# The second half's top-k search of an audio tower moves from the first two turns into a loop over turns 3 to 11

**Profile.** The page is one execution under the profiler, slowest core; times in us unless marked ns, Lnnn a source line. Parts: engine busy times, 40 slices in busy tenths (PEclk is TensorE's granted clock), DMA queues, the critical chain, the costliest instruction groups (busy, mean ns, idle before and its releaser), DMA issues.

```text
span 2533.4 us, 46757 instructions
## 1 busy us (share of the span) xinstructions
PE 2202.2 (87%) x16830; PEld 1269.0 (50%) x16830; DVE 1720.4 (68%) x3462; ACT 1232.2 (49%) x1850; POOL 1568.3 (62%) x1834
## 2 busy tenths in 40 slices
PE   8757999999999999999999999999999999997863
PEld 5424555555555555555555555555555555554542
DVE  1676677777676677777777777667777777764553
ACT  6413555555545555555555554555555555554320
POOL 2156676666666667677766666666767776621657
PEclk9869999999999999999999999999999999999977
DMA  9205511111111110111111111111011111113442
GB/s 215 68 18 145 165 45 44 44 44 44 44 44 44 44 32 25 29 42 42 42 41 41 41 41 40 40 39 31 22 25 38 39 39 39 39 33 69 111 93 47
DMA packets 139156, 134.72 MB, mean 53 GB/s; under 512 B 16829, under 2 KB 133929, under 8 KB 137190
## 3 DMA queue, kind: packets, MB, share of 16 engines
q1 hardware_dynamic: 123494, 123.43, 19.4%
q0 software_dynamic: 15616, 10.69, 1.6%
HBM read 100.91 MB, written 42.07 MB: 56 GB/s over the span
## 4 chain that ended last, share of the span: by engine, by line
PE 46%; DVE 30%; ACT 9%; issue 7%; POOL 2%; DMA 1%; DVEq 0%; POOLq 0%; SPq 0%
DVE nmax L1590 10%; PE ps L1013 6%; PE ps L926 4%; PE ps L879 4%; PE ps L945 4%; PE ps L861 3%; PE ps L914 3%; PE ps L1007 3%; PE ps L894 2%; PE ps L989 2%; PE ps L1080 2%; PE ps L980 2%; PE ps L955 2%; ACT probt L1279 2%; PE ps L852 2%
## 5 line engine op out<-in xcount | busy, mean ns | idle before, releaser
L768 POOL TENSOR_SCALAR pick<-kept_iota,place 125x150 f32<-125x150 f32 x1488 | 1259.9, 865 | 106.0 <-PE ps L879 106.0
L798 POOL DMA_INDIRECT slots<-rows,slot x90 | 120.8, 1342 | 539.9 <-DVE slot L1865 471.4
L1590 DVE TENSOR_REDUCE nmax<-ps 100x4 f32<-100x1500 f32 x192 | 328.6, 1711 | 46.6 <-PE ps L894 46.6
L1279 ACT ACTIVATE probt<-ps 125x1200 f32<-125x1200 f32 x192 | 224.0, 1167 | 124.8 <-PE ps L917 120.4
L989 PE MATMUL ps<-cen,f1w 128*128 128x375 f32 x512 | 192.8, 498 | 23.0 <-DVE cen L1654 21.0
L894 PE MATMUL ps<-kt,bq 32*100 32x375 f32 x1536 | 173.5, 521 | 43.1 <-DVE nmax L1590 42.5
L1319 ACT ACTIVATE ff<-ps,vec 128x750 f32<-128x750 f32 x128 | 112.9, 882 | 147.5 <-PE ps L989 147.3
L827 POOL DMA_INDIRECT out<-pick,xc x128 | 130.1, 1016 | 82.8 <-DVE pick L1893 46.7
L998 PE MATMUL ps<-ff,f2c 128*128 128x375 f32 x512 | 171.7, 477 | 0.0
L914 PE MATMUL ps<-bq,kt 32*125 32x300 f32 x1536 | 158.2, 473 | 11.7 <-ACT probt L1279 10.6
L989 PEld LDWEIGHTS ps<-cen,f1w 128*128 128x128 f32 x512 | 89.7, 190 | 119.4 <-DVE cen L1654 41.5
(11 more groups left out here) (312 smaller groups left out, 4545.9 us busy)
## 6 DMA issues: line engine op xcount, KB each, us to landing
spread<-place_scratch SPq DMA_DIRECT2D x64, 585.9 KB
spread<-place_scratch SPq DMA_DIRECT2D x64, 293.0 KB
slots<-empty SPq DMA_DIRECT2D x8, 1950.0 KB, 21.8
probt<-slots SPq DMA_DIRECT2D x16, 975.0 KB
p_xin<-in_x SPq DMA_DIRECT2D x32, 336.0 KB
xin<-in_x SPq DMA_DIRECT2D x32, 336.0 KB
out<-rows SPq DMA_DIRECT2D x32, 187.5 KB
out<-pick,xc POOLq DMA_INDIRECT x128
```

What stands on the lines that cost most here:

```text
L768: last = pool.tensor_scalar(pick[:, c, KTOP * h:KTOP * h + KTOP], kept_iota[0:LC, :], place[:, c, h:h + 1], None, ALU.is_equal)
L1279: act.activation(probt[:, c, :, :], ps[0:LC, 0:NP, 0:PQ], ACT.Exp).then_inc(sA["prob_ready"], 1)
L1590: dve.tensor_reduce(nmax[:, n, m, :], ps[0:QC, 0:NP, 0:LH], AX.X, ALU.max, negate=True)\
```

**Starting point.**

- median of 3 runs: 2543.53 us (2534.05 to 2544.21)
- profiled execution, its own time: 2535.23 us
- its span: 2533.4 us
- TensorE (PE) busy: 2202.2 us, 87%
- VectorE (DVE) busy: 1720.4 us, 68%
- GpSimd (POOL) busy: 1568.3 us, 62%
- ScalarE (ACT) busy: 1232.2 us, 49%
- chain of waits that ended last: PE 46%, DVE 30%, ACT 9%, issue 7%

**Task.**

```python
k_top = max(1, int(L * TOP_FRAC))                # 150 of 750
q = split_heads(x @ q_w + q_b)
q_norm = jnp.sum(q * q, axis=-1)
_, top_idx = jax.lax.top_k(q_norm, k_top)
mask = jnp.zeros((B, H, L), bool).at[bi, hi, top_idx].set(True)
q = q * mask[..., None]
scores = jnp.einsum('bhld,bhmd->bhlm', q, k) * scale
probs = jax.nn.softmax(scores, axis=-1)
attn = jnp.einsum('bhlm,bhmd->bhld', probs, v)
...
h = _L0_tok_ref(x, ...)                          # attention, feed-forward, convolution, pooling
h = h + _L0_attn_ref(_layernorm(h, axis=-1), ...)  # selective scan
h = h + _L0_ffn_ref(_layernorm(h, axis=-1), ...)   # experts
```

**Modification.** The search of the late rows is taken out of turns 0 and 1. The loop over turns 3 to 30 becomes two: one over turns 3 to 11 whose turns hold two rounds each (one after the copy of the places, one ahead of the scan's output), and one over turns 14 to 30 without; turns 12 and 13 are written out. The rest of the search and the ranking stand at the end of turn 12, behind the residual; TensorE's transposes and ScalarE's copy open turn 13, where the ranks are also stored. The 8 found values and the mask get memory of their own or that of `late`, in place of tiles of stage C.

```diff
-    l_top8 = hn[:, 0:8]
-    l_mask = xs_sz[:, :, :].rearrange("p n t -> p (n t)")
+    l_top8 = sb("l_top8", [128, 8])
...
+    LATE = 3 + KTOP // 8 // 2
+
     def turns(turn, eng):
...
-        with eng.Fori(3, B - 1) as i:
+        with eng.Fori(3, LATE) as i:
+            turn(i, i - 1, i - 2, search=True)
+        turn(LATE, LATE - 1, LATE - 2)
+        turn(LATE + 1, LATE, LATE - 1)
+        with eng.Fori(LATE + 2, B - 1) as i:
             turn(i, i - 1, i - 2)
...
-                if isinstance(a, int) and a == 1:
+                if isinstance(a, int) and a == LATE + 1:
                     store_late()
+                    sp.wait_ge(s_ps, 32)
...
-                if isinstance(a, int) and a == 1:
+                if isinstance(a, int) and a == LATE + 1:
                     pe.wait_ge(s_k[1], 3)
+                    pe.wait_ge(sC["rows_ready"], a - 2)
+                    pe.wait_ge(sC["base_ready"], a - 2)
                     for c in range(NL):
                         last = pe.transpose(ps[0:LC, 6 + c // 4, 128 * (c % 4):128 * (c % 4) + 128],
                                             l_rank[:, LC * c:LC * c + LC], ident[:, :])
...
             def c_center(c, k):
                 if k == 0:
                     pe.wait_ge(sB["h_ready"], c + 1)
-                    if not later(c):
+                    if isinstance(c, int) and c == LATE - 1:
                         pe.wait_ge(s_tc, 2)
...
                 Z, Y = dense(c), dense(c) and c > ND
+                if A: turn_late(a)
                 if Y: turn_own(c - 1)
...
                 if A: attend_out(a)
-                if A: turn_late(a)
...
+                if A: copy_late(a)
                 if C: c_square(c, 0)
...
                 if A: attention_out(a)
-                if A: copy_late(a)
...
             def find(i):
-                if i > 0:
-                    dve.wait_ge(s_r[1], i)
+
+                dve.wait_ge(s_r[1], i + 1)
+                if not isinstance(i, int):
+                    dve.sem_inc(sA["dve_seen"], 1)
                 dve.max(l_top8[:, :], late[:, :]).then_inc(s_m[1], 1)
...
-            def select(a, turn, first, end):
-
-                if isinstance(a, int) and a == turn:
-                    for i in range(first, end):
-                        find(i)
-                        remove(i)
+            def select(a, k):
+
+                find(2 * a + (k - 6))
+                remove(2 * a + (k - 6))
...
                 if A and more: copy_places(a + 1)
+                if search: select(a, 0)
                 if C: block_in(c)
...
-                if A: select(a, 0, 0, 1)
-                if A: select(a, 1, 15, 16)
                 if A: row_max(a, 1)
...
                 if A: max_parts(a, asteps)
-                if A: select(a, 0, 5, 6)
                 if C: decays(c, csteps)
                 if C: decays2(c, csteps)
-                if A: rank_late(a)
...
                 if A: spread_kept(a, 0)
                 if Z: slots_step(1)
+                if search: select(a, 1)
                 if C: scan_out(c, csteps)
...
-                if A: select(a, 0, 6, 12)
                 if A: head_rows(a, asteps)
                 if A: head_parts(a, asteps)
-                if A: select(a, 0, 12, 15)
...
                 if A: residual(a)
+                if A: rank_late(a)
+                if A: late_copied(a)
```

More of the change, by code:

```diff
@@ L623, in layers @@
         nrow_done nrow_ready st_done prob_ready av_done att_ready att_turned z_ready z_parts place_loaded
-        spread_ready spread_done heads_ready out_done ao_ready x_kept res_ready a_dve pool_seen""")
+        spread_ready spread_done heads_ready out_done ao_ready x_kept res_ready a_dve pool_seen dve_seen""")
     sA.update(x_loaded=v["s_x"], zeroed=v["s_zero"])
@@ L733, in load_expert, with turn @@
                       .then_inc(loaded[e % NE], 16)
-            def turn(a, b, c, more=True):
-                if isinstance(a, int) and a == 2:
-                    sp.wait_ge(s_ps, 32)
+            def turn(a, b, c, more=True, search=False):
                 if a is not None and more:
@@ L1511, in remove @@
                 dve.wait_ge(s_m[1], i + 1)
+                if not isinstance(i, int):
+                    dve.sem_inc(sA["dve_seen"], 1)
                 dve.match_replace(late[:, :], l_top8[:, :], late[:, :], -1.0).then_inc(s_r[1], 1)
-            def select(a, turn, first, end):
-                if isinstance(a, int) and a == turn:
-                    for i in range(first, end):
-                        find(i)
-                        remove(i)
+            def select(a, k):
+                find(2 * a + (k - 6))
+                remove(2 * a + (k - 6))
             def rank_late(a):
-                if isinstance(a, int) and a == 1:
+                if isinstance(a, int) and a == LATE:
                     find(FULL)
@@ L1528, in rank_late, with late_copied @@
                     dve.match_replace(late[:, :], l_top8[:, :], late[:, :], -1.0).then_inc(s_r[1], 1)
-                    dve.wait_ge(s_r[1], FULL + 1)
-                    dve.tensor_scalar(l_mask[:, :], late[:, :], 0.0, None, ALU.is_lt).then_inc(s_k[1], 1)
+                    dve.wait_ge(s_r[1], FULL + 2)
+                    dve.tensor_scalar(late[:, :], late[:, :], 0.0, None, ALU.is_lt).then_inc(s_k[1], 1)
                     dve.wait_ge(s_k[1], 1)
-                    dve.tensor_tensor_scan(l_rank[:, :], l_mask[:, :], l_mask[:, :], 0.0, ALU.add, ALU.max)\
+                    dve.tensor_tensor_scan(l_rank[:, :], late[:, :], late[:, :], 0.0, ALU.add, ALU.max)\
                        .then_inc(s_k[1], 1)
                     dve.wait_ge(s_k[1], 2)
-                    dve.tensor_tensor(l_rank[:, :], l_rank[:, :], l_mask[:, :], ALU.mult).then_inc(s_k[1], 1)
+                    dve.tensor_tensor(l_rank[:, :], l_rank[:, :], late[:, :], ALU.mult).then_inc(s_k[1], 1)
                     dve.wait_ge(s_k[1], 3)
                     dve.tensor_copy(l_rank16[:, :], l_rank[:, :]).then_inc(s_p16, 1)
+            def late_copied(a):
+                if isinstance(a, int) and a == LATE + 1:
+                    dve.wait_ge(s_tc, 2)
             def first_picks():
@@ L1548, in copy_places @@
             def copy_places(a):
-                if isinstance(a, int) and a == 3:
-                    dve.wait_ge(s_tc, 2)
                 if later(NL * a):
@@ L1931, in turn @@
                 if Bb: normed(b, 1, "ln1_g", "ln1_b", bsteps)
-                if A: select(a, 0, 0, 1)
-                if A: select(a, 1, 15, 16)
                 if A: row_max(a, 1)
                 if C: depthwise(c, csteps)
-                if A: select(a, 0, 1, 2)
-                if A: select(a, 1, 16, 17)
                 if A: row_max(a, 2)
@@ L1941, in turn @@
                 if C: silus(c, csteps)
-                if A: select(a, 0, 2, 3)
-                if A: select(a, 1, 17, 18)
                 if A: row_max(a, 3)
@@ L1947, in turn @@
                 if C: softplus(c, csteps)
-                if A: select(a, 0, 3, 4)
                 if A: row_max(a, 4)
@@ L1951, in turn @@
                 if C: softplus2(c, csteps)
-                if A: select(a, 0, 4, 5)
                 if A: row_max(a, 5)
@@ L1993, in turn @@
                         steps.end()
+            dve.sem_inc(s_r[1], 1)
             copy_places(0)
```

**After the run.** The edit hardly moved the run time (+0.20%).

| | before | changed |
|---|---|---|
| median of 20 runs | 2539.02 us (2534.05 to 2544.86) | 2545.43 us (2541.18 to 2547.88) |
| profiled execution, its span | 2533.4 us | 2539.5 us |
| TensorE (PE) busy | 2202.2 us | 2202.2 us |
| VectorE (DVE) busy | 1720.4 us | 1719.4 us |

The ratio to the kernel before is 1.0020, with a 95% interval of 1.0014 to 1.0027: 3.6 to 6.9 us slower. Measured again beside a repeat of the kernel before, the changed kernel took 2547.18 us against 2539.63, ratio 1.0034 (1.0021 to 1.0048).

What follows compares the result with a forecast made beforehand. Taking the turn as a chain alternating between TensorE and VectorE, where rounds count only if TensorE waits, it summed -5.4 + 1.5 + 9.4 + 2 = +7.5 us and predicted 2550 us, 2538 to 2561; faster 0.07, same 0.71, slower 0.22.

Steps and rivals of the forecast that it cites:

- The forecast hold at turn 13: Start of turn 13: TensorE stands about 9.4 us for the ranking, the transposes (0.8 us) and a copy (1.1 us).
- a lower clock: Turn 13 after the long stop: half a chance of some 4 to 5 us, entered as 2 us.
- the sum: All terms together: -5.4 + 1.5 + 9.4 + 2 = +7.5 us, 0.3%, slower.
- The gain of the first turns: Turns 0 and 1 without search: 5.4 us less, from 1.3 in turn 0, 2.7 and 1.4 in turn 1.
- the forecast part: Scores of turn 0: about 3.4 us a step against 3.5 without the round, counted as 1.3 us gained.
- The rounds in the turns: Nine turns lose 0.1 to 0.3 us each at the round ahead of the scan's output: 1.5 us added.
- The way to slower: Turn 13 at 1.2 GHz for a dozen microseconds, rounds costing 0.3 us each: near 2559 us; slower had 0.22.
- The way to faster: Turn 0 keeps 2.4 GHz once its gaps shrink, giving some 14 us: near 2537 us; faster had 0.07.

**Why the prediction was right or wrong.**

The kernel became slower by 3.6 to 6.9 us of 2539, and the main cause is the start of turn 13: TensorE, which works in a fixed order, had the transposes of the ranks as its first work there, and the ranking that they need had only begun on VectorE behind the residual. TensorE stood 7.61 us, and the stretch from turn 12 to turn 13 took 81.12 us instead of 68.54. With the ranking spread over VectorE's waits in turn 12, and all else of the change kept, that stretch took 69.73 us and the kernel ran at 0.998 of the one before (0.997 to 0.999) instead of 1.002.

**The forecast hold at turn 13 was right in kind and nearly in size.** I had 9.4 us for the stop with the transposes and the copy, and half a chance of 4 to 5 us for a lower clock, together 11.4; the trace shows 12.58, and 12.06 in a second one. Set beside the kernel with the spread ranking, the 12.58 us are 7.77 of waiting for the ranks, 1.19 for the transposes and the copy at full clock, and 3.63 for the lower clock (3.07 in the second trace). So the stop cost 8.96 us, not 9.4, and the clock nearer to the 4 to 5 us than to the 2 that went into the sum. The terms written beside the 9.4 make only 7.9 (6.0 for the ranking, 0.8, 1.1), and the prediction does not say what the other 1.5 us are. It took the residual to end about when TensorE starts the next turn; in the trace the ranking began 1.81 us after the end of the output product (1005.73 against 1003.92), as the residual waits for ScalarE first. The Trainium skill, on the page "TensorE: Matmul & The Clock Gate" in the section "HAM oscillation — how this bites in real kernels", describes such a thing: TensorE that waits between bursts falls back to the lower clock and starts the next burst cold. The trace agrees: after the stop of 7.61 us the keys took 2.71 us against 1.50 a turn earlier, and the granted clock of the stretch is 0.92 between neighbours at 1.00.

**The gain of the first turns was a little smaller, and not where I put it.** Predicted 5.4 us, measured 4.28, and 3.41 in a second trace of the changed kernel. Turn 0 gave 3.08 us, not 1.3. Its scores gave the forecast part, 1.23 us from their first block to the products behind them, at 3.43 us a step. The rest is the clock: the attention product took 4.95 us instead of 5.99 and the products that spread the heads 3.06 instead of 5.74, while the gather of the kept queries came slower (4.90 us against 3.23). Turn 1 gave 1.20 us, not the 4.1 of its waits and of the transposes at its end. Both waits went (1.99 and 1.17 us became none and 0.39) and the keys came 1.4 us closer behind the output product, but the clock fell for a while in turn 1, whose granted mean is 0.90 instead of 0.95: a feed-forward product took 2.87 us instead of 1.53, the convolution 4.13 instead of 3.31. In five traces without the search in the first three turns these took 202.96 to 204.12 us, in three with it 207.24 to 208.97; turn 0 alone varied between 66.27 and 68.94 us in those five.

**The rounds in the turns cost nothing.** Predicted 1.5 us for nine turns, because the round ahead of the scan's output should take a little longer than the wait of 1.89 us that it fills. Six of the nine turns took 68.51 or 68.52 us, against 68.53 before, and with the ranking spread over waits all nine together took 616.78 us, as before. The 0.61 us that these turns took more in the first trace, and the 1.70 in the second, are three and seven turns longer by 0.24 us at one VectorE instruction; with the loop split and no round in it, six of the nine were longer in the same way.

**The step that failed was the weighing of the sum.** I had +7.5 us, and set it aside as lying "inside the scatter of the times before (2534 to 2544)", so that no difference was the likeliest outcome in my words. Single runs scatter by that much; the ratio of twenty runs to twenty is known to 0.0007 either way, and a sum of 7.5 us in 2540 is 0.003. The sum said slower, and slower it was: 1.0020, and 1.0034 in the second measurement, around the 1.003 forecast. The median of three from which I started, 2543.53 us, was also 4.5 us above the median of twenty, 2539.02; from that one my sum gives 2546.5 us against 2545.43 measured.

**That the sum came so close to the measured times is in part luck.** Its errors went both ways: the gain of the first turns was 1.1 to 2 us too large and the rounds 1.5 us, the lower clock 1.1 to 1.6 us too small, and the split of the loop had no term at all, though single turns are longer in each of the seven traces with a split loop and none is in the one without (in the two traces of the changed kernel 8 and 17 of 26, 1.6 and 4.1 us together). By stretches these two traces lie 9.85 and 12.69 us above the one of the kernel before, which was of a run 3.8 us under its median (2535.23 against 2539.02 us); the medians differ by 6.4 and 7.6.

**The way to slower that I named** had the clock down for a dozen microseconds. In the trace that nearly came: over the 10.1 us from 1011.5 to 1021.6 the granted clock was 0.58, and that is the 3.63 us. **The way to faster** needed turn 0 at 2.4 GHz in its scores; they stayed at half clock from the third block on.

Left open: loops split in two, with nothing else changed, took 1.0013 of the kernel before (1.0003 to 1.0022) and in a second measurement 1.0005 (0.9995 to 1.0014). A part of up to some microseconds may be the split's; it is not what mainly tells the changed kernel from the one before, since the changed kernel measured beside the second took 6.4 us more.

**What to carry to other kernels.**

Work moved out of a crowded stretch paid here only when its last step, the hand-over, moved into a wait as well: 18 search rounds cost nothing in the loop, and one ranking of 5.75 us, placed where another engine's first instruction of the turn needed it, cost 12.6. With engines that keep a fixed order, put the consumer as late as its user allows (here the places of clip 16, copied in turn 15), or the producer into waits that are already there; both took the loss away here (1.0001 and 0.998 of the kernel before). And weigh a forecast sum against the uncertainty of the measured median, not against the spread of single runs.

**What the runs showed that I had not expected.**

- TensorE lost its clock behind short waits too. With ten products put into the stop, 6.46 us of work, the waits left were 1.32 and 0.95 us with the transposes between them, and the product and the keys that followed still ran slow (1.59 and 2.40 us, against 0.79 and 1.50 a turn earlier in the changed kernel). The granted clock was 1.00 in the ten products and the transposes, 0.50 in the product and 0.56 in the keys. With no wait ahead of the transposes, and 1.07 us behind them, the product and keys ran at full clock (0.87 and 1.43 us).
- One VectorE instruction of 375 columns, always the same one, took 0.55 us in some turns and 0.68 to 0.79 in others, and each such turn was about 0.24 us longer. It appeared only in kernels with a split loop, in 1 to 23 of 26 turns, and its cause stays open.
